# Attention with a routed feed-forward: the value product with probabilities as the stationary operand

**Profiler page.** One profiled execution on the slowest core, in us unless ns is written; L12 is line 12 of the kernel. 1 busy time (PEld: TensorE's weight loads), 2 busy tenths in 40 slices (PEclk: granted clock), 3 DMA queues, 4 the chain that ended last, 5 costly groups with the idle time before them and its releaser, 6 DMA issues. The chain is left out here.

```text
span 801.1 us, 21198 instructions
## 1 busy us (share of the span) xinstructions
PE 693.3 (87%) x6795; PEld 601.7 (75%) x6796; DVE 400.7 (50%) x959; ACT 334.7 (42%) x648; POOL 350.7 (44%) x531
## 2 busy tenths in 40 slices
PE   4799999997999999974099999999999799999930
PEld 3688888886888888863088888888888688888820
DVE  4366676765667677654334444443434244444410
ACT  2366666665676767561033323232323123232200
POOL 3135457575475757565403323233323233333430
PEclk9799999998999999996599999999999899999985
DMA  4224445463618181714593454536364533333227
GB/s 141 83 65 181 138 176 196 155 218 128 217 55 310 48 293 40 277 42 119 138 346 57 94 165 98 161 53 204 59 198 98 150 52 56 53 58 58 28 33 216
DMA packets 54538, 105.26 MB, mean 131 GB/s; under 512 B 6456, under 2 KB 44608, under 8 KB 50752
## 3 DMA queue, kind: packets, MB, share of 16 engines
q1 hardware_dynamic: 29952, 74.20, 26.2%
q0 software_dynamic: 13440, 17.90, 13.5%
q10 hardware_dynamic: 11072, 12.14, 5.6%
HBM read 57.99 MB, written 50.43 MB: 135 GB/s over the span
## 5 line engine op out<-in xcount | busy, mean ns | idle before, releaser
L371 POOL DMA_INDIRECT sums<-V,META x72 | 111.7, 1551 | 257.1 <-issue 214.8
L495 PE MATMUL PS<-W,XST_high 128*128 x576 | 187.4, 407 | 0.0
L429 DVE TENSOR_TENSOR w_raw<-PS,w_raw 128x512 f32<-128x512 f32 x72 | 49.8, 692 | 174.4 <-ACT w_raw L403 174.4
L495 PEld LDWEIGHTS PS<-W,XST_high 128*128 128x128 f32 x576 | 104.7, 192 | 19.3
L521 PE MATMUL PS<-W,HST_high 128*128 x576 | 112.9, 294 | 6.5 <-DVE V L444 6.3
L403 ACT ACTIVATE w_raw<-PS 128x512 f32<-128x512 f32 x72 | 43.1, 599 | 173.3 <-PE PS L495 173.3
L495 PE MATMUL PS<-W,XST_low 128*128 x288 | 114.1, 396 | 0.0
L1064 ACT ACTIVATE AT<-PS,delta_col 128x1024 f32<-128x1024 f32 x64 | 71.4, 1116 | 62.9 <-PE PS L1206 61.5
L521 PEld LDWEIGHTS PS<-W,HST_high 128*128 128x128 f32 x576 | 89.2, 191 | 7.3 <-issue 7.1
L860 DVE TENSOR_REDUCE NM<-PS 128x8 f32<-128x1024 f32 x64 | 78.0, 1219 | 17.5 <-PE PS L1199 16.3
L521 PE MATMUL PS<-W,HST_low 128*128 x288 | 81.7, 284 | 0.0
(11 more groups left out here) (163 smaller groups left out, 1289.7 us busy)
## 6 DMA issues: line engine op xcount, KB each, us to landing
split_weights<-W SPq DMA_DIRECT2D x14, 1536.0 KB
W<-split_weights SPq DMA_DIRECT2D x14, 1536.0 KB, 8.5
XP<-routed_rows ACTq DMA_DIRECT2D x72, 129.0 KB, 2.1
X<-in_x_dram SPq DMA_DIRECT2D x16, 256.0 KB, 2.8
CTX<-in_ctx_dram SPq DMA_DIRECT2D x16, 256.0 KB, 3.5
w_raw<-in_L_ffn_w_gate_dram SPq DMA_DIRECT2D x8, 512.0 KB
w_raw<-in_L_ffn_w_up_dram SPq DMA_DIRECT2D x8, 512.0 KB
w_raw<-in_L_ffn_w_down_dram SPq DMA_DIRECT2D x8, 512.0 KB
```

Source lines behind the costliest of these rows:

```text
L371: pool.indirect_dma_start(sums[:, :], bass.IndirectOffsetOnAxis(ap=META[:, t % TPI, 1:2].bitcast(U32), axis=0), YS[:, t % TPI, :], None, c ...
L429: dve.tensor_tensor(HS[:, t % 2, :], bank(2 * (t % 2) + 1), SG[:, t % 2, :], ALU.mult).then_inc(h_ready, 1)
L495: ins = pe.matmul(bank(2 * (t % 2) + n), XST[a][:, t % 2, k * P:(k + 1) * P], W[:, bass.ds(w0 + (b * EW + (2 * k + n) * F), F)], start=(k ...
```

**Timings so far.**

- median of 3 runs: 804.31 us (803.37 to 804.98)
- the profiled execution's own time: 802.85 us
- span of its profile: 801.1 us
- TensorE matmul busy: 693.3 us, 87%
- TensorE weight loads busy (beside matmuls): 601.7 us, 75%
- VectorE busy: 400.7 us, 50%
- ScalarE busy: 334.7 us, 42%
- GpSimd busy: 350.7 us, 44%
- mean granted TensorE clock, share of full speed: 0.944

**Task.**

```python
def _L0_xcond_ref(q, k, v, tau, delta, Wq, bq, Wk, bk, Wv, bv, Wo, bo):
    ...
    scores = jnp.einsum('blhe,bshe->bhls', qh, kh)
    scores = scores * tau[:, None, None, :] + delta[:, None, None, :]
    a = jax.nn.softmax(scale * scores, axis=-1)
    out = jnp.einsum('bhls,bshd->blhd', a, vh).reshape(B, L, D)
    return out @ Wo.T + bo
...
x = x + _L0_xcond_ref(_layernorm(x, axis=-1), ctx_1024, ctx_1024, condB_tau[:, None], ...)
x = x + _L0_ffn_ref(_layernorm(x, axis=-1), L0_ffn_router_w, ...)
```

**Change tried.** The two operands of the value product change places. Before, the values of a head (128 x 32) are loaded and 128 columns of probabilities are streamed, four heads side by side in four column groups of the array. After, the probabilities of a head (128 x 128) are loaded and 17 columns of values are streamed; the result has the token on the partitions. ScalarE's copy of the contexts and the four transposes of it are gone, and VectorE normalises straight from the bank that the value product writes. The semaphores of the removed steps go, and the first values of a batch now wait until VectorE has read the contexts of the batch before.

```diff
@@ VectorE, step 3 of a batch
-                        dve.wait_ge(ott_done, it * BPI + bl + 1)
-                        by_head = bank(7).rearrange("p (h r) -> p h r", r=PADH)
+                        dve.wait_ge(av_done, it * PPI + 2 * (bl + 1))
+                        by_head = bank(4).rearrange("p (h r) -> p h r", r=PADH)
@@ ScalarE, step 2 of a batch
-                    bl = (loc - 6) // G
-                    if inside(it, BPI, bl, NB):
-                        act.wait_ge(av_done, it * PPI + 2 * (bl + 1))
-                        if inside(it, BPI, bl - 1, NB):
-                            act.wait_ge(ott_done, it * BPI + bl)
-                        act.activation(OT[:, :], bank(4), ACT.Copy).then_inc(ot_ready, 1)
@@ TensorE, values
                 if h == 0 and inside(it, BPI, k // 2 - 1, NB):
-                    pe.wait_ge(ot_ready, it * BPI + k // 2)
+                    pe.wait_ge(on_step, it * BPI * 2 + 2 * (k // 2))
                 for c in range(KC):
                     for g in range(G):
-                        ins = pe.matmul(PS[PADH * g:PADH * (g + 1), 4, (2 * c + h) * P:(2 * c + h + 1) * P],
-                                        V[:, ub, b, G * (2 * c + h) + g, :],
+                        head = G * (2 * c + h) + g
+                        ins = pe.matmul(bank(4)[:, PADH * head:PADH * head + E + 1],
                                         AT[:, k % 2, g // 2, (2 * c + g % 2) * P:(2 * c + g % 2 + 1) * P],
-                                        start=True, stop=True)
+                                        V[:, ub, b, head, 0:E + 1], start=True, stop=True)
@@ TensorE, transposes of the normalised contexts, step 0
                         pe.wait_ge(on_step, it * BPI * 2 + 2 * (bl + 1))
+                        if inside(it, BPI, bl - 1, NB):
+                            pe.wait_ge(ln2_step, it * BPI * 3 + 3 * (bl - 1) + 1)
@@ TensorE, step 3
-                        pe.wait_ge(ot_ready, it * BPI + bl + 1)
-                        if inside(it, BPI, bl - 1, NB):
-                            pe.wait_ge(ln2_step, it * BPI * 3 + 3 * (bl - 1) + 1)
-                        for q in range(G):
-                            ins = pe.transpose(bank(7)[:, q * P:(q + 1) * P], OT[:, q * P:(q + 1) * P], ident[:, :])
-                        ins.then_inc(ott_done, 1)
```

More of the change, by code:

```diff
@@ L149, in build @@
         NM = sb("NM", [P, G, PADH])
-        OT = sb("OT", [P, G * P])
         rden = sb("rden", [P, H])
@@ L237, in build @@
         av_done = sem("av_done")
-        ot_ready = sem("ot_ready")
-        ott_done = sem("ott_done")
         on_step = sem("on_step")
@@ L1083, in step @@
                 if j == 2:
-                    bl = (loc - 6) // G
-                    if inside(it, BPI, bl, NB):
-                        act.wait_ge(av_done, it * PPI + 2 * (bl + 1))
-                        if inside(it, BPI, bl - 1, NB):
-                            act.wait_ge(ott_done, it * BPI + bl)
-                        act.activation(OT[:, :], bank(4), ACT.Copy).then_inc(ot_ready, 1)
-                if j == 2:
                     bl = (loc - 10) // G
@@ L1323, in step @@
                 if j == 3:
-                    bl = (loc - 7) // G
-                    if inside(it, BPI, bl, NB):
-                        pe.wait_ge(ot_ready, it * BPI + bl + 1)
-                        if inside(it, BPI, bl - 1, NB):
-                            pe.wait_ge(ln2_step, it * BPI * 3 + 3 * (bl - 1) + 1)
-                        for q in range(G):
-                            ins = pe.transpose(bank(7)[:, q * P:(q + 1) * P], OT[:, q * P:(q + 1) * P], ident[:, :])
-                        ins.then_inc(ott_done, 1)
                     bl = (loc - 11) // G
```

**After the run.** Run time went up by 12.2%.

The changed kernel takes 901.01 us (median of 4, 900.39 to 906.79) where the kernel before takes 804.0 us in the same comparison: 12.2% slower, ratio 1.1221, 95% interval 1.1174 to 1.1269. That is 97 us, and 23 us above the top of the forecast range.

The account below looks back on a forecast made before the run. TensorE was taken to bound the attention stage. Adding the loads and taking off transposes, their wait and shrinking waits gave 804 + 86 - 15 - 3 - 8 = 864 us; predicted 862 us, 8 chances in 10 between 826 and 878.

Parts of the forecast that it names:

- TensorE bounds the stage: Attention stage: TensorE, busy 151.15 of 160 us and strictly in order, sets the time, with value matmuls amid that order.
- The pace of the loads, 0.11 us: Value product: full f32 probability loads follow one another 0.11 us apart, as the gate logits' loads do; columns don't set pace.
- 86 us for these loads: Value product: sixteen loads take 1.75 us in place of 0.38, so 1.35 us more in each of 64 phases.
- 15 us for the transposes and 3 us for their wait: Context transposes removed: four a batch, 0.46 us of loads over 32 batches, and their wait for the copy, 3.2 us.
- 8 us off for shrinking waits: TensorE's remaining waits shrink as it arrives later, above all the 5.7 us one for the normalised tokens; 8 us for all.
- The rival for a faster kernel, loads 0.02 us apart: Value product: narrow streams let loads follow as fast as the old ones, giving 786 us; chance of faster 0.06.

**Why the prediction was wrong.**

The forecast was 862 us, 826 to 878, slower almost for certain; 901.01 us were measured. **The main cause of the loss is the loading of 128 columns of float32 probabilities for each head in place of 32 of values; about two fifths of the loss (39 of the 94 us in the attention stage) is TensorE's clock, which fell because only 17 columns are streamed over each of those loads.** With the operands swapped back and all else kept the kernel took 805.47 us; with the loads kept and 80 columns streamed on average 853.47 us. So some 48 us of the 97 go when the streams are widened, 37 to 39 of them in the stage, and the other 48 when the wide loads go as well.

The stage by parts, each a difference of two traces, one execution each, over the span from the first to the last value load. A single wait of 3.0 to 6.7 us near the middle of the stage, which every trace has and for which the profile names no releaser, is taken off. A difference is uncertain by some 3 us:

| step | stage | difference |
|---|---|---|
| before | 317.5 us | |
| wide loads, 80 columns streamed, copy and transposes kept | 388.4 us | +71 us |
| copy and transposes removed | 372.3 us | -16 us |
| 17 columns streamed | 411.2 us | +39 us |

- **TensorE bounds the stage, so its added work arrives in the time.** Right for what was added. It is only just so in the kernel before: with less TensorE work in either of two ways (the swapped-back product without its transposes, or loads of 32 columns) the time stays at 805 us, and TensorE's wait for the normalised tokens grows from 5.7 to 14.0 and 23.1 us (in the stage from nothing to 7.4 and 15.9 us). The clock is lower in both as well (0.96 and 0.95 against 0.99 from 60 to 340 us), and how much of the missing gain is its part is open.
- **The pace of the loads, 0.11 us, taken from the gate logits.** Right: sixteen loads take 1.86 us, (1.86 - 0.19) / 15 = 0.11 us apart. The Trainium skill, in "TensorE: Matmul & The Clock Gate", section "LDWEIGHTS (loading the stationary operand)", puts a load at its columns / 1.2 ns, an estimate of 107 ns for 128 columns. At the full clock the trace agrees; at the lower one it does not, as sixteen loads take 3.49 us there, (3.49 - 0.33) / 15 = 0.21 us apart.
- **86 us for these loads.** Too high, since the old product was priced at 0.38 us, the loads alone, while it held TensorE until 0.58 us, when the next load began. First load to next load is 0.58 us before and 1.70 to 1.78 us after, which makes (1.74 - 0.58) x 64 = 74 us; 71 us were measured.
- **15 us for the transposes and 3 us for their wait, taken off.** Right in size once the loads are there: putting the work back beside them cost 16 us in the stage. It holds in that order only. Taken out of a stage with light loads the same work gained nothing.
- **8 us off for shrinking waits.** Right in size, but not at the place named. TensorE's idle time in the stage, without the single wait, is 14.7 us before and 4.9 us after, 9.8 us less, of which 2.5 us is the transposes' wait for the copy. The wait for the normalised tokens lies behind the stage in both kernels and fell only from 5.7 to 4.4 us. With the transposes kept the idle time is 9.8 us, so the measured 71 us already hold 5 us of this.
- **The step that failed: no term for the clock.** The sum took every row at the full clock. From 60 to 340 us the mean clock is 0.87 after and 0.99 before, which is 73 against 6 us at 1.2 GHz. TensorE did not stand still for this: it was busy 271.92 of those 280 us. In a low stretch the six loads of the product with Wo take 1.40 us, at the full clock 0.76 to 0.79 us, in either kernel. Wider streams over the same loads brought the clock to 0.97 and the stage down by 39 us. Over the whole stage the clock is 0.86 with 17 columns and 0.98 with 80, that is 117 and 15 us at the lower level; 100 us at half the pace can cost up to 50 us, so the 39 us fit. The sum, which has no such term, comes within 11 us of the kernel with 80 columns, 853.47 us, and most of that rest is the load term, 15 us too high.
- **The rival for a faster kernel, loads 0.02 us apart.** It fell: that pace belongs to loads of 32 columns that go side by side. With such loads, 16 of them took 0.22 us.

The Trainium skill, in "TensorE: Matmul & The Clock Gate", section "What's actually happening", says that the clock gate follows how busy TensorE has been. The profile's busy time does not tell these kernels apart in that way: it is 271.92 of 280 us with 17 streamed columns, at a clock of 0.87, and 267.81 us with 80 columns, at 0.97. The Trainium skill, in the same page, section "HAM oscillation — how this bites in real kernels", ties falls of the clock to idle gaps. One low stretch of the changed kernel fits that, 241.6 to 255.1 us at 0.50, around the end of a wait of 5.1 us. Most do not, and there the measurement decides: from 296 to 299 us the engine is busy 3.00 of 3.00 us at 0.52. The trace has 27 separate low stretches in the stage with 17 columns, and one each with 80 and with 128. Widths between 17 columns and 80 on average were not tried.

**What to carry to other kernels.**

Which operand is held decided twice here: the loaded columns set the pace when the stream was short (1.86 us for 16 loads of 128, 0.22 us for 16 of 32), and the short streams over wide loads cost the clock for the work behind them too. Look at the granted clock of the stretch, not at busy time alone, before adding up durations. Where loads bound the pace, try a wider stream: here it cost nothing and gave back 47.5 us. Price a removal in the kernel in which it happens: the four transposes a batch were worth 16 us of the stage beside the heavy loads, and with their copy nothing in the time without them.

**What the runs showed of the hardware that was not expected.**

- The granted clock fell to 0.50 with TensorE busy all the time (3.00 of 3.00 us) in a stage whose value product loads 128 columns and streams 17: 0.87 on average from 60 to 340 us, against 0.97 with 80 streamed columns over the same loads.
- Loads go by the granted clock: the same sixteen loads take 1.86 us at 1.00 and 3.49 us at 0.50.
- 128 streamed columns go beside a load of 128: sixteen loads, which are eight products, took 1.86 us with 17, with 80 and with 128 columns, and the kernel took 859.04 us with 128 and 853.47 us with 80 columns (the intervals of their ratios overlap).
